# Nine element-wise operations of the first and the last graph move from GpSimd to VectorE

**Trace summary.** The page is one execution under the profiler, slowest core; times in us unless marked ns, Lnnn a source line. Parts: engine busy times, 40 slices in busy tenths (PEclk is TensorE's granted clock), DMA queues, the critical chain, the costliest instruction groups (busy, mean ns, idle before and its releaser), DMA issues.

```text
span 1001.6 us, 21981 instructions
## 1 busy us (share of the span) xinstructions
PE 943.2 (94%) x7736; PEld 927.9 (93%) x7736; DVE 784.9 (78%) x2967; ACT 699.7 (70%) x1447; POOL 675.3 (67%) x713
## 2 busy tenths in 40 slices
PE   6689999999999999999999999999999999999973
PEld 5578999999999999999999999999999999999863
DVE  3657788888888888888888888888888888888753
ACT  2256777777777777777777777777777777777642
POOL 1147777677777676777777676777776777777552
PEclk9799999999999999999999999999999999999997
DMA  8111111122221112222111122221112221101000
GB/s 246 43 43 54 39 48 33 64 64 65 64 64 34 52 44 64 64 64 64 60 37 39 58 64 65 63 64 42 55 33 64 64 64 64 54 23 33 22 22 21
DMA packets 59101, 55.81 MB, mean 56 GB/s; under 512 B 6384, under 2 KB 58608, under 8 KB 58992
## 3 DMA queue, kind: packets, MB, share of 16 engines
q1 hardware_dynamic: 58992, 54.42, 17.7%
HBM read 46.02 MB, written 8.39 MB: 54 GB/s over the span
## 4 chain that ended last, share of the span: by engine, by line
PE 90%; DVE 5%; issue 2%; ACT 1%; POOL 1%; DMA 0%; SPq 0%; ACTq 0%; POOLq 0%; DVEq 0%
PE ps L1021 42%; PE ps L1028 21%; PE ps L1010 18%; PE ps L1125 3%; PE ps L1111 1%; PE ps L1106 1%; PE ps L1034 1%; PE ps L1212 1%; PE ps L1152 1%; PE ps L1119 1%; DVE sm L738 0%; DMA cols<-in_bkey 0%; POOL sm L334 0%; DVE wk_lo L704 0%; ACT X L437 0%
## 5 line engine op out<-in xcount | busy, mean ns | idle before, releaser
L334 POOL TENSOR_TENSOR sm<-sm,minus_half 128x2 f32<-128x2 f32 x128 | 89.4, 698 | 78.7 <-DVE sm L749 78.7
L437 ACT ACTIVATE X<-Z,sm 128x256 f32<-128x256 f32 x192 | 104.8, 593 | 46.8 <-POOL sm L336 46.7
L1021 PE MATMUL ps<-Y,RB 128*128 128x258 f32 x768 | 110.5, 286 | 13.2 <-issue 10.8
L330 POOL TENSOR_TENSOR RB<-E,RB 128x512 fp32r<-128x512 f32 x64 | 83.0, 1297 | 54.2 <-ACT RB L432 54.2
L1021 PEld LDWEIGHTS ps<-Y,RB 128*128 128x128 f32 x768 | 97.6, 188 | 20.4 <-issue 17.4
L1010 PE MATMUL ps<-wk_hi,RA 128*128 128x256 f32 x512 | 101.5, 282 | 1.2 <-DVE Y L753 1.2
L738 DVE BATCH_NORM_STATS2 sm<-Z 128x6 f32<-128x256 f32 x256 | 95.4, 414 | 1.2
L330 POOL TENSOR_TENSOR RB<-U,RB 128x512 fp32r<-128x512 f32 x32 | 41.5, 1296 | 69.0 <-ACT RB L432 69.0
L1010 PEld LDWEIGHTS ps<-wk_hi,RA 128*128 128x128 f32 x512 | 82.9, 188 | 1.4 <-DVE Y L753 1.4
L432 ACT ACTIVATE Y<-ps 128x512 fp32r<-128x512 f32 x96 | 56.6, 590 | 37.1 <-DVE K L848 34.0
L330 POOL TENSOR_TENSOR RL<-R,RH 128x1024 fp32r<-128x1024 f32 x32 | 77.0, 2405 | 3.5 <-ACT RH L432 3.5
(11 more groups left out here) (200 smaller groups left out, 3388.6 us busy)
## 6 DMA issues: line engine op xcount, KB each, us to landing
A<-in_adjT SPq DMA_DIRECT2D x96, 256.0 KB, 3.0
xT<-in_xT SPq DMA_DIRECT2D x32, 256.0 KB, 3.8
x<-in_x SPq DMA_DIRECT2D x32, 256.0 KB, 3.2
out_x<-O SPq DMA_DIRECT2D x32, 256.0 KB, 2.2
st_w<-in_W2T SPq DMA_DIRECT2D x1, 512.0 KB, 6.1
st_w<-in_W1T SPq DMA_DIRECT2D x1, 512.0 KB, 6.2
R<-in_bk SPq DMA_DIRECT2D x1, 384.0 KB, 6.4
R<-in_Wkey SPq DMA_DIRECT2D x1, 256.0 KB, 2.9
```

Source lines behind the costliest of these rows:

```text
L330: pool.tensor_tensor(lo, full, hi.bitcast(F32), ALU.subtract).then_inc(s[done], 1)
L334: pool.tensor_tensor(rstd(l, g), veps(l, g), minus_half[:, :], ALU.pow).then_inc(s["rs" + l], 1)
L437: last = act.activation(dst[:, t, :], src[:, t, :], ACT.Identity, bias=nbias(l, g)[:, t:t + 1], scale=rstd(l, g)[:, t:t + 1])
L1021: pe.matmul(out, lhs(i, k, a), rhs(i, k, b), start=(i % per_bank == 0 and k == 0 and m == 0), stop=False)
```

**Old kernel.**

| what | value |
|---|---|
| time before, three runs | 1006.4 us median (1001.98 to 1006.6) |
| the profiled execution's own time | 1003.73 us |
| its span | 1001.6 us |
| PE busy | 943.2 us, 94% |
| DVE busy | 784.9 us, 78% |
| ACT busy | 699.7 us, 70% |
| POOL busy | 675.3 us, 67% |
| PE busy in 500 to 900 us | 395.84 of 400.00 |
| PE busy in 0 to 45 us | 9.33, 9.04 and 7.68 of 15.00 each |
| PE busy in 950 to 980 us | 8.55, 6.68 and 6.85 of 10.00 each |
| PE busy in 980 to 990 and 990 to 1002 us | 5.73 of 10.00, 2.00 of 12.00 |
| chain that ended last | PE 90%, DVE 5%, issue 2%, ACT 1%, POOL 1% |

**Task.**

```python
# layer 0: attention weighted by the adjacency
weight = adj * exp((x @ Wq.T + bq) @ (x @ Wk.T + bk).T)
x = layernorm(x + (weight / weight.sum(-1)) @ (x @ Wv.T + bv))
# layer 1: transition = normalised adj * exp(leaky_relu(si + sj + ab)), three powers
H = x @ Wk[0] + bk[0] + T @ x @ Wk[1] + bk[1] + T @ (T @ x) @ Wk[2] + bk[2]
x = layernorm(x + relu(H))
# layer 2: two hypergraph convolutions with H = (adj != 0), relu and layer norm between them
y = D * H @ (B * H.T @ (layernorm(relu(D * H @ (B * H.T @ (x @ W1.T)) + b1)) @ W2.T)) + b2
x = layernorm(2 * x + y)      # the layer adds x once, the stack once more
# layer 3: mean over neighbours, concatenation, one weight
x = layernorm(x + relu(concat([x, adj @ x / adj.sum(-1)]) @ W.T))
```

**Patch.** For the first and the last graph alone, two products with the adjacency (`pT`, `T`) and seven low parts (`pT_lo`, `T_lo`, `w1_lo`, `x2_lo`, `u_lo`, `r_lo`, `yf_lo`) return at once on GpSimd, and nine new steps on VectorE do the same work with the same waits and semaphores. `yf_lo` ran on GpSimd at lag 3; its new step on VectorE runs at lag 2, right behind `yf`. For the other 30 graphs nothing changes.

```diff
+        def first_or_last(at):
+            return at() in (1, B)
...
             def pT(g, at, loaded):
+                if first_or_last(at):
+                    return
                 pool.wait_ge(s["eT"], at())
                 pool.wait_ge(ld_A0[g % 2], loaded())
                 pool.tensor_tensor(E0[:, :, :], E0[:, :, :], A0[g % 2][:, :, :], ALU.mult).then_inc(s["pT"], 1)
...
+            def edge_pT(g, at, loaded):
+                if not first_or_last(at):
+                    return
+                dve.wait_ge(s["eT"], at())
+                dve.wait_ge(ld_A0[g % 2], loaded())
+                dve.tensor_tensor(E0[:, :, :], E0[:, :, :], A0[g % 2][:, :, :], ALU.mult).then_inc(s["pT"], 1)
...
+            def edge_x2_lo(g, at, loaded):
+                if not first_or_last(at):
+                    return
+                dve.wait_ge(s["x2_hi"], at())
+                low_part(RB2[:, 1], X2[:, :, :], RB2[:, 0], "x2_lo")
...
             def tick(run, k):
                 run(v_lo_step, 0)
+                run(edge_x2_lo, 2)
                 run(u, 2)
+                run(edge_u_lo, 2)
                 run(z3, 3)
                 run(lk, 1)
                 run(stats3, 3)
...
                     layer1_biases()
                     layer1_weights()
                 run(x2b, 2)
+                run(edge_T, 1)
                 run(y0_sb, 1)
+                run(edge_T_lo, 1)
                 run(stats4, 4)
                 run(binv_step, 0)
                 run(x3T_lo, 3)
+                run(edge_pT, 0)
                 run(w1, 1)
+                run(edge_w1_lo, 1)
+                run(edge_pT_lo, 0)
                 run(sqs, 2)
+                run(edge_r_lo, 2)
                 if k == 0:
                     layer1_folded()
                 if k == 0:
...
                 run(hstat, 2)
                 run(x1T_lo, 0)
                 run(yf, 2)
+                run(edge_yf_lo, 2)
                 run(z4, 3)
                 run(scol, 0)
```

More of the change, by code:

```diff
@@ L959, in stats4, with edge_pT_lo @@
                 layer_norm_stats(Z3, "4", g, at)
+            def edge_pT(g, at, loaded):
+                if not first_or_last(at):
+                    return
+                dve.wait_ge(s["eT"], at())
+                dve.wait_ge(ld_A0[g % 2], loaded())
+                dve.tensor_tensor(E0[:, :, :], E0[:, :, :], A0[g % 2][:, :, :], ALU.mult).then_inc(s["pT"], 1)
+            def edge_pT_lo(g, at, loaded):
+                if not first_or_last(at):
+                    return
+                dve.wait_ge(s["pT_hi"], at())
+                low_part(RB0[:, 1], E0[:, :, :], RB0[:, 0], "pT_lo")
@@ new lines, in edge_T, with edge_T_lo @@
+            def edge_T(g, at, loaded):
+                if not first_or_last(at):
+                    return
+                dve.wait_ge(s["e1"], at())
+                dve.wait_ge(ld_A1[g % 2], loaded())
+                dve.tensor_tensor(E1[:, :, :], E1[:, :, :], A1[g % 2][:, :, :], ALU.mult).then_inc(s["T"], 1)
+            def edge_T_lo(g, at, loaded):
+                if not first_or_last(at):
+                    return
+                dve.wait_ge(s["T_hi"], at())
+                low_part(RB1[:, 1], E1[:, :, :], RB1[:, 0], "T_lo")
@@ new lines, in edge_w1_lo, with edge_u_lo @@
+            def edge_w1_lo(g, at, loaded):
+                if not first_or_last(at):
+                    return
+                dve.wait_ge(s["w1_hi"], at())
+                low_part(RA1[:, 1], R1[:, 0:2, :], RA1[:, 0], "w1_lo")
+            def edge_x2_lo(g, at, loaded):
+                if not first_or_last(at):
+                    return
+                dve.wait_ge(s["x2_hi"], at())
+                low_part(RB2[:, 1], X2[:, :, :], RB2[:, 0], "x2_lo")
+            def edge_u_lo(g, at, loaded):
+                if not first_or_last(at):
+                    return
+                dve.wait_ge(s["u_hi"], at())
+                low_part(RB2[:, 1], U2[:, :, :], RB2[:, 0], "u_lo")
@@ L961, in tick, with edge_r_lo, edge_yf_lo @@
+            def edge_r_lo(g, at, loaded):
+                if not first_or_last(at):
+                    return
+                dve.wait_ge(s["r_hi"], at())
+                low_part(RL2[:, :, :], R2[:, :, :], RH2[:, :, :], "r_lo")
+            def edge_yf_lo(g, at, loaded):
+                if not first_or_last(at):
+                    return
+                dve.wait_ge(s["yf_hi"], at())
+                low_part(RY2[:, 1], YF2[:, :, :], RY2[:, 0], "yf_lo")
             def tick(run, k):
                 run(v_lo_step, 0)
+                run(edge_x2_lo, 2)
```

**Outcome.** Change in run time: +0.71%.

With the change the kernel takes 1010.0 us (median of 14 runs, 1008.11 to 1013.46), against 1003.93 us before (14 runs, 1001.27 to 1006.6). The ratio is 1.0071 with a 95% interval of 1.0058 to 1.0084: about 7.1 us slower. The profiled execution after took 1008.54 us with a span of 1006.8 us, 5.2 us over the span before.

What follows compares the result with a forecast made beforehand. The prediction took TensorE to bound the kernel between the ends, so only the first and last ticks move. Its terms, 1.0 + 1.8 + 0.5 - 0.3 = +3.0 us, gave 1009 us, range 1004 to 1013.

Steps and rivals of the forecast that it cites:

- the case called likeliest, within 0.5%: Whole kernel: the time stays within 0.5% of the kernel before, no change by the bound; chance 0.67.
- The middle does not move: Between the ends TensorE is busy nearly all the time, so only the first and last ticks can move.
- x2_lo behind z4, u_lo ahead of z3 in the tail, +1.8 us: Tail: x2_lo waits for an earlier graph's z4, and z3 comes only after u_lo; +1.8 us on the chain.
- The last yf_lo ahead of z4, +0.5 us: At the last yf: yf_hi and yf_lo end at 977.4, z4 at 979.4, where z3 began at 978.87; +0.5 us.
- r_lo and w1_lo end before TensorE wants them: At the ends: TensorE's high terms take over a microsecond and hide most of a low part; no separate size.
- Tick 0, +1.0 us: VectorE's weight preparation gets pT, a wait and pT_lo, about 2.0 us; without GpSimd's product 1.07 come back; net +1.0.
- Faster operations, -0.3 us: At the ends: VectorE needs 0.69 us per low part against GpSimd's 1.29; only some 0.3 us back in all.
- Collisions, named in the forecast as the way to 1014 us: VectorE's new operations meet GpSimd's for neighbouring graphs; five more stretched by 1.07 us on the chain give near 1014 us.

**Why the prediction was right in direction and short in size.**

The prediction said: TensorE bounds the middle, so only the ends move; VectorE's fixed order costs 1.0 us in tick 0 and 1.8 + 0.5 us in the tail; faster operations give 0.3 back; +3.0 us in all, 1009 us, and most likely within 0.5%. Measured were 1010.0 us and a ratio of 1.0071 (1.0058 to 1.0084), about +7.1 us. The time lies in the range of 1004 to 1013 us, the direction holds, and the case called likeliest, within 0.5%, did not come. That 1009 lies so near to 1010.0 is partly luck: it is 3.0 us added to 1006.4, the median of the three runs known then, where 14 runs gave 1003.93. A base 2.5 us too high made up for part of a change sized 4.1 us too small.

**The main cause.** The moved operations took VectorE's time ahead of steps that the chain waits for, where they had lain beside it on GpSimd: r_lo of the first graph alone held z0 of the third graph for 2.00 us, and x2_lo and u_lo of the last graph made z3 of the graph before it 2.0 us later. (z0, h1, z3 and z4 are the VectorE steps that form what goes into the layer norms of layers 0, 1, 2 and 3; w1 and u are products in layers 1 and 2; `_lo` and `_hi` are the low and high parts.) With VectorE made to wait at all nine places but GpSimd left to do the work, the kernel took 1002.86 us, a ratio of 1.0001 to the kernel before; so the waits alone are not the cost. VectorE has slack there, and it is the work behind the waits that goes beyond it. With the first graph's operations alone on VectorE the ratio was 1.0042, with the last graph's alone 1.0034. With all moved except x2_lo and u_lo it was 1.0040 instead of 1.0071 (95% intervals 1.0025 to 1.0055 and 1.0058 to 1.0084).

**The middle does not move: right.** From 115 to 900 us TensorE is busy 777.00 us after, 776.98 before.

**x2_lo behind z4, u_lo ahead of z3 in the tail, +1.8 us: right, with two parts that offset each other.** After the change x2_lo started at 960.97 us, right behind z4, TensorE waited 1.29 us for it, and z3 lost 2.0 us between the last h1 and its start (0.7 late there, 2.7 late here). Giving only these two back to GpSimd returned 1.7 us at z3. The prediction put 1.35 us between the end of x2_lo and u, where the trace has 0.8, and only 1.3 us from there to the end of u_lo, where u, the wait for ScalarE and u_lo took 2.1 us.

**The last yf_lo ahead of z4, +0.5 us: right in kind.** The last z3 lost another 0.35 us.

**r_lo and w1_lo end before TensorE wants them: this step failed.** From that the prediction put their cost at nothing. It asked only when TensorE needs the low part itself, and not what stands behind it in VectorE's order. r_lo of the first graph ran 2.00 us on VectorE directly ahead of z0 of the third graph, and giving it back to GpSimd as well took another 2.2 us off the stretch between the first and the last graph's transpositions, though the time of that kernel, a ratio of 1.0038, did not show it. w1_lo of the first graph, behind 0.70 us of waiting for its high part, made the second graph's z0 1.2 us late; with the wait alone it was 0.4 us late. Giving x2_lo and u_lo back took 0.6 us off this stretch. Together these make most of the 4.1 us by which it grew, of which the prediction had none. In the tail h1, a step of layer 1, was 0.7 us late: 0.4 us were there already at the step w1, which stands behind T_lo, and the rest followed w1_lo, which took 1.47 us on VectorE. That is another unpriced term.

**Tick 0, +1.0 us: the pair of terms was right, the sum around it was not.** From the last step ahead of them to the folding matmuls that wait for VectorE the change added 0.9 us (20.65 to 29.36 before, 18.51 to 28.14 after). But two things followed. GpSimd's bias addition, freed from its place behind T, stretched VectorE's split of W1 from 1.21 to 2.28 us; holding it back brought 1.21 again, though no time that the runs can tell. And the 16 folding matmuls themselves took 3.78 instead of 5.91 us. In sum the stretch from that last step to the first transposition shrank by 0.1 us.

**Faster operations, -0.3 us: not isolated.** No run shows this term by itself.

**Collisions, named in the forecast as the way to 1014 us: real, smaller.** Four VectorE operations of the new order met one of GpSimd's: 2.00 us for r_lo and 2.28 us for the split of W1 where 1.21 is usual for 1024 columns, and 1.47 and 1.26 us for w1_lo and yf_lo where 0.69 is. That is 3.2 us more than alone. It is part of what the missed terms cost, but no run separates it from the place in the order, except for the split of W1, where its end changed no time that the runs can tell.

**What to carry to other kernels.**

Before work moves to a faster engine, ask what stands right behind each insertion in that engine's program order and who waits for that; an operation that costs 2.40 us beside the chain is cheaper than one of 1.21 us on it. Price a moved operation at both ends: its new neighbours on the one engine, and what its absence lets run earlier on the other, since a freed operation can land on a critical one. And where few graphs are in the pipeline, compare stretches between the same event in both traces and not the spans, because the start alone differed by 2 us between these two executions.

**What the runs showed of the hardware.**

**Where an operation with both inputs in SBUF met another on VectorE and GpSimd, the one that began later was delayed until the other was done.** GpSimd's w1_lo ran from 87.09 to 88.38 us, and 88.38 plus the 1.21 us that VectorE needs alone gives 89.59; VectorE's r_lo, begun at 87.46, ended at 89.46. In the tail GpSimd's r_lo ended at 951.20, plus 0.69 gives 951.89; VectorE's w1_lo, begun at 950.29, ended at 951.76. It goes the other way too: a low part that GpSimd began at 951.17, during that w1_lo, took 1.73 us instead of 1.29. So the cost is about what is left of the other operation, between 0.57 and 1.07 us on VectorE here, and not a fixed factor. The Trainium skill, in "SBUF — State Buffer", section "Who interferes with whom", says that a VectorE instruction with two inputs in SBUF contends with a GpSimd instruction that reads SBUF, and that issue order decides which one blocks. These traces agree: w1_lo and r_lo, both inputs in SBUF, began second and waited, while the last operation of z4, with one input in PSUM, kept its 0.69 us at 960.36 us in the midst of a low part that GpSimd ran from 959.88 to 961.15.

**TensorE's clock gave part of the cost back.** The 16 folding matmuls took 5.91, 5.88 and 5.69 us in the profiled kernels whose first graph stays on GpSimd (the kernel before, the one that moves only the last graph's operations, and the one in which VectorE only waits), and 3.78, 3.77, 3.95, 4.32 and 4.32 us in the five where its pT and pT_lo moved. The stretch of 28 to 32 us by engine (busy time and instructions of PE, PEld, DVE, ACT and POOL, then the granted clock, the DMA share and GB/s), first before, then after:

```profile
28.00:32.00 4.00, 2.97 (x8) 2.22 (x8) 3.59 (x17) 0.75 (x2) 0.08 (x1) 0.50 0.63 195
```

```profile
28.00:32.00 4.00, 3.93 (x20) 3.45 (x20) 2.52 (x13) 0.00 (x0) 0.90 (x2) 0.97 0.11 36
```

The granted clock was 0.50 before, its lower level of 1.2 GHz, and 0.97 after, nearly the full 2.4 GHz. The clock is not all of it: in the two kernels with 4.32 us it reads 1.00 from 28 to 36 us. What TensorE's clock followed here was not isolated. An estimate from these rows: the change would have cost about 2 us more, had the folding kept its 5.9 us.
